# A graph-network kernel whose dense stage opens with another order on VectorE and TensorE

### Which function is being tuned?

```python
def ref(h, src, dst, edge_attr, distances, atom_z, node_mult, W1, b1, W2, b2, emb, adaptW, gamma, beta):
    gate = silu(edge_attr @ W1.T + b1) @ W2.T + b2
    ei, ej = emb[atom_z[src]], emb[atom_z[dst]]
    gate = gate + sum(ei * (ej @ adaptW.T), axis=-1, keepdims=True)
    cw = where(distances < 6.0, 0.5 * (cos(pi * distances / 6.0) + 1.0), 0.0)
    mj = node_mult[dst]
    msg = gate * h[dst] * (cw * mj)[:, None]
    agg = segment_sum(msg, src, N)
    tot = segment_sum(mj, src, N)
    agg = agg / clip(tot, 1e-08, None)[:, None]
    x = h + agg
    mu = mean(x, axis=-1, keepdims=True)
    var = mean(square(x - mu), axis=-1, keepdims=True)
    return (x - mu) / sqrt(var + 1e-5) * gamma + beta

out = layernorm(x + ref(x, ...))
```

### What does the change do?

On VectorE the totals and reciprocals of tiles 2 and 3 (the third and fourth, counted from 0) move from turn 1 into turn 2. There the sum of squares of tile 0 and its inverse deviation now come first, then these totals and reciprocals, then the product of tile 2. In turn 3 the sum of squares of tile 1 comes ahead of the product of tile 3. On TensorE the beginnings of z tiles 0, 1 and 2 are issued together once the first total has been taken; before, the beginning of tile 0 was issued right behind the sparse stage and those of tiles 1 and 2 each ahead of the rest of its own tile. From tile 3 on nothing is changed.

```diff
--- before.py
+++ after.py
@@ -825,7 +825,7 @@
 
             def turn_t(n, f, on):
                 single = on(0) and f < 2
-                fresh = f % 2 == 1 and on(-1)
+                fresh = f % 2 == 1 and f >= 3 and on(-1)
                 pair = f >= 2 and f % 2 == 0 and on(0)
 
                 def total(k, g, a, b):
@@ -895,21 +895,28 @@
                         if f == 1:
                             V.tensor_copy(p_gam, gam[:, :, :]).then_inc(s_gam, 1)
 
-                if f in (2, 3):
+                def inverse():
+
+                    if on(2) or on(5):
+                        a, b = 0 if on(2) else CJ, 2 * CJ if on(5) else CJ
+                        dve.wait_ge(s_sd, n - 1)
+                        if f >= 4 and f - 4 < NST:
+                            dve.wait_ge(s_u, n - 3)
+                        if f >= 7:
+                            dve.wait_ge(s_o, n - 6)
+                            dve.wait_ge(s_op, n - 6)
+                        V.reciprocal(rs[f % 2][:, a:b, :], sd[:, a:b, :]).then_inc(s_rs, 1)
+
+                if f == 2:
+                    sums()
+                    inverse()
+                    total(n, f, 0, 2)
+                    invert(n, f, 0, 2)
                     product()
-                    sums()
                 else:
                     sums()
                     product()
-                if on(2) or on(5):
-                    a, b = 0 if on(2) else CJ, 2 * CJ if on(5) else CJ
-                    dve.wait_ge(s_sd, n - 1)
-                    if f >= 4 and f - 4 < NST:
-                        dve.wait_ge(s_u, n - 3)
-                    if f >= 7:
-                        dve.wait_ge(s_o, n - 6)
-                        dve.wait_ge(s_op, n - 6)
-                    V.reciprocal(rs[f % 2][:, a:b, :], sd[:, a:b, :]).then_inc(s_rs, 1)
+                    inverse()
                 if fresh:
                     total(n + 1, f + 1, 0, 2)
                 if single:
@@ -1050,17 +1057,27 @@
 
 
 
-            def turn_t(n, f, on):
-                if not on(4):
-                    return
-                k, q, w = n - 4, (f - 4) % TRING, (f - 4) % ZRING
-                if f - 4 >= ZRING:
+            def begin(k, f):
+
+                w = f % ZRING
+                if f >= ZRING:
                     pe.wait_ge(s_o, k - (ZRING - 1))
                     pe.wait_ge(s_op, k - (ZRING - 1))
                     pe.sem_inc(s_pe, 1)
                 for a, b in SPLIT:
                     mm(row_z(w, a, b), ones[:, :], bet_k[:, :, :].broadcast_to([BK, b - a, H]), start=True, stop=False)
                     mm(row_z(w, a, b), identf[:, :], xc[:, bass.ds(k * CJ + a, b - a), :], start=False, stop=False)
+
+            def turn_t(n, f, on):
+                if not on(4):
+                    return
+                k, q, w = n - 4, (f - 4) % TRING, (f - 4) % ZRING
+                if f == 4:
+                    pe.wait_ge(s_rm, 1)
+                    for g in range(ZRING):
+                        begin(g, g)
+                elif f - 4 >= ZRING:
+                    begin(k, f - 4)
                 pe.wait_ge(s_vs, k + 1)
                 pe.sem_inc(s_pe, 1)
                 for a, b in SPLIT:
```

### What did one profiled run look like?

The page is one execution under the profiler, slowest core; times in us unless marked ns, Lnnn a source line. Parts: engine busy times, 40 slices in busy tenths (PEclk is TensorE's granted clock), DMA queues, the critical chain, the costliest instruction groups (busy, mean ns, idle before and its releaser), DMA issues.

```text
span 872.4 us, 13894 instructions
## 1 busy us (share of the span) xinstructions
PE 646.7 (74%) x3490; PEld 501.7 (58%) x3490; DVE 709.5 (81%) x2424; ACT 477.1 (55%) x1316; POOL 713.9 (82%) x544
## 2 busy tenths in 40 slices
PE   0576786686866757668778587578519999999996
PEld 0466676675755757667677476567404555555553
DVE  5583999898989889889888587568847999999995
ACT  0545555444444454445445243244116999999996
POOL 7778888888888888888888878877659999999993
PEclk9975766767667686776655555555758999999999
DMA  7997444445444444454443434342253555555532
GB/s 238 405 409 202 92 92 83 81 86 87 87 87 86 76 68 82 86 88 87 87 86 55 83 51 87 51 69 15 11 154 121 185 184 190 177 194 178 196 116 114
DMA packets 76103, 107.44 MB, mean 123 GB/s; under 512 B 36978, under 2 KB 55938, under 8 KB 74242
## 3 DMA queue, kind: packets, MB, share of 16 engines
q1 hardware_dynamic: 40416, 95.55, 32.8%
q0 software_dynamic: 34496, 10.06, 15.6%
q10 hardware_dynamic: 1122, 1.04, 0.4%
HBM read 62.32 MB, written 44.29 MB: 122 GB/s over the span
## 4 chain that ended last, share of the span: by engine, by line
POOL 33%; PE 25%; DMA 17%; issue 13%; DVE 9%; ACT 1%; ACTq 0%; SPq 0%; POOLq 0%; DVEq 0%
POOL sums L457 25%; DMA sums<-arena 11%; POOL arena L443 8%; PE ps L1072 7%; PE ps L1063 7%; PE ps L1067 7%; DMA arena<-in_attr 3%; PE ps L1062 2%; DVE arena L717 2%; DVE ps L700 1%; DVE ps L761 1%; DMA bet<-in_beta 1%; DMA arena<-in_table,arena 1%; DVE ps L778 1%; DMA arena<-sums 1%
## 5 line engine op out<-in xcount | busy, mean ns | idle before, releaser
L457 POOL DMA_INDIRECT sums<-arena x196 | 309.8, 1580 | 69.7 <-issue 58.2
L443 POOL DMA_INDIRECT arena<-in_table,arena x196 | 194.7, 994 | 59.8 <-issue 50.3
L1014 PE MATMUL ps<-arena 128*128 128x196 bf16 x784 | 131.7, 358 | 59.0 <-ACT arena L515 58.9
L1027 PEld LDWEIGHTS ps<-arena 128*128 128x128 f32 x980 | 161.6, 252 | 14.6 <-DVE arena L807 6.4
L1027 PE MATMUL ps<-arena 128*128 128x50 f32 x980 | 155.3, 329 | 6.1 <-DVE arena L807 6.1
L1014 PEld LDWEIGHTS ps<-arena 128*128 128x128 bf16 x784 | 109.7, 144 | 72.8 <-ACT arena L515 65.2
L515 ACT ACTIVATE arena<-arena 128x512 bf16<-128x512 int32 x196 | 130.0, 716 | 27.9 <-DMA arena<-in_attr 14.8
L580 ACT ACTIVATE arena<-ps,rs 128x48 f32<-128x48 f32 x536 | 107.8, 334 | 7.2 <-DVE arena L927 6.0
L522 ACT ACTIVATE arena<-ps,arena 128x512 bf16<-128x512 f32 x49 | 33.6, 686 | 141.3 <-PE ps L972 141.3
L542 ACT ACTIVATE arena<-ps,arena 128x48 f32<-128x48 f32 x196 | 60.6, 389 | 90.3 <-issue 82.2
L717 DVE SCALAR_TENSOR_TENSOR arena<-arena 128x128 f32<-128x128 int32 x196 | 99.7, 546 | 0.0
(11 more groups left out here) (115 smaller groups left out, 1114.4 us busy)
## 6 DMA issues: line engine op xcount, KB each, us to landing
sums<-xc SPq DMA_DIRECT2D x14, 1400.0 KB, 23.8
out<-arena SPq DMA_DIRECT2D x45, 408.0 KB, 2.4
xc<-in_x SPq DMA_DIRECT2D x44, 408.0 KB, 4.5
arena<-in_src_row SPq DMA_DIRECT2D x49, 256.0 KB, 3.3
arena<-sums SPq DMA_DIRECT2D x45, 225.0 KB, 2.6
arena<-sums SPq DMA_DIRECT2D x45, 200.0 KB, 2.4
arena<-in_attr SPq DMA_DIRECT2D x49, 80.0 KB, 4.0
arena<-in_table,arena POOLq DMA_INDIRECT x196, 4.2
```

Of the source, the lines that this page charges most:

```text
L443: pool.indirect_dma_start(tg[r][:, t, :], None, table, bass.IndirectOffsetOnAxis(ap=cols[:, g:g + 1], axis=0)).then_inc(s_tg[r], 16)
L457: pool.indirect_dma_start(sums, bass.IndirectOffsetOnAxis(ap=idx[r][:, t:t + 1], axis=0), agg[q][:, t, :], None, compute_op=ALU.add).then_ ...
L1014: last = mm(p_look[g][:, b * ZW:(b + 1) * ZW], above[f % 2][:, k, t * P:(t + 1) * P], zdiff[:, k, :], start=(k == 0), stop=(k == ZK - 1))
L1027: last = mm(p_agg[:, k * S:(k + 1) * S], mk[:, o:o + P], rhs[:, t, :], start=(t == k), stop=(t == C - 1))
```

### How fast was the old version?

| what | value |
|---|---|
| median of three executions | 872.72 us (870.72 to 872.73) |
| the profiled execution | 874.54 us, its span 872.4 us |
| mean granted clock of TensorE | 0.743 |
| first load of sums for the dense stage issued | 639.80 us |
| first total on VectorE (L838) | 642.54 us |
| 640 to 650 us: busy PE, DVE, ACT, POOL; granted clock | 0.00, 5.99, 0.88, 3.81 us; 0.50 |
| 650 to 660 us: the same | 7.72, 6.19, 4.16, 9.16 us; 0.50 |
| 760 to 820 us: the same | 59.83, 54.98, 56.35, 58.66 us; 1.00 |

### What happened to the run time?

New time over old: 0.9955, so close to no change.

The changed kernel took 870.65 us (median of 12 runs, 866.17 to 871.66) against 873.83 us for the kernel before (12 runs, 870.72 to 875.78). The ratio is 0.9955, with a 95% interval of 0.9939 to 0.9972: 3.9 us less, between 2.4 and 5.3. (The ratio is not that of the medians: these differ by 3.2 us, and the means by 3.7.) The forecast was 868.9 us and a gain of 3.8 us.

What follows compares the result with a forecast made beforehand. TensorE was taken to bound the dense stage from 668 us (busy 59.83 of 60 us); z tile 3 beginning 4.3 us earlier, less 0.5 us, left 3.8 us: 868.9 us, between 866.8 and 871.6, chances 0.74 faster, 0.21 within 0.3%, 0.05 slower.

Steps and rivals of the forecast that it cites:

- Tile 0's sum first: VectorE, dense stage: tile 0's sum of squares starts near 647.1 us, not 648.99; GpSimd's gamma step ends 1.7 us sooner.
- The later product of tile 2: VectorE: tile 2's product ends about 650.5 us instead of 649.1, costing GpSimd some 0.2 us of waiting.
- TensorE at full clock in tile 0: TensorE, after three beginnings in formerly idle time: tile 0's last matmuls take 1.37 us, not 3.06, 1.7 us more gained.
- Beginnings of tiles 1 and 2 out of the way: TensorE: these beginnings no longer stand between GpSimd and TensorE, so GpSimd sets the pace; no separate time given.
- GpSimd's pace: First dense tiles: 1.56 + 1.91 + 1.10 = 4.57 us a tile; tile 2's gamma step ends at 662.6 us.
- what was given back: First dense tiles: 0.5 us of the gain expected back, as GpSimd and TensorE run with next to no margin.
- forecast 4.3 us on TensorE: TensorE: tile 3 begins at 664.0 us, behind tile 2's last matmuls, 4.3 us ahead of 668.31.
- The rival that the prediction named: TensorE falls to half clock, builds z tiles 0 to 5 at twice the time; near 874 us, no chance of its own.

### Why was the prediction right?

**The main cause.** The first three tiles of the dense stage end 3.6 to 3.8 us sooner: 22.0 us from the first total to the beginning of z tile 3 in two traces, where the kernel before took 25.6 to 25.8 us in three. Behind that point nothing changed (203.8 to 204.1 us in every trace), since TensorE is the busiest engine there and is hardly ever idle (59.8 of 60 us busy from 760 to 820 us, before and after). So the head start went into the time undiminished: a ratio of 0.9955, and 0.9963 when repeated, which are 3.9 and 3.2 us of 873. The larger part of it is VectorE's order, which brings GpSimd's work on tile 0 forward by 1.8 us and so takes away a wait of 1.02 us that TensorE had within tile 0. With that order alone the same stretch took 23.6 and 22.6 us in two traces (2.1 and 3.1 us less), and the kernel took 0.9957 and 0.9970 of the time before. With TensorE's part alone it took 23.9 us in one trace (1.8 us less), with a ratio of 0.9991 that does not tell it from no gain. The parts overlap: together they reach 22.0 us, and not the sum of both.

**Tile 0's sum first, 1.7 us for GpSimd.** The prediction had GpSimd's scaling of tile 0 start 1.9 us sooner and its gamma step end 1.7 us sooner. Measured from the first total they came 1.96 and 1.81 us sooner. The old order had put a wait for the loads of tiles 2 and 3, their totals and the product of tile 2 ahead of a sum whose input had been ready for 2.0 us. The later product of tile 2 was expected to keep GpSimd waiting for 0.2 us, and did so for 0.1. This step was right.

**TensorE at full clock in tile 0.** The prediction took the last matmuls of tile 0 at the full clock, 1.37 us instead of 3.06. They took 1.61, and the granted clock was 1.00 from 650 us on. The step was right in kind, with 1.45 us in place of 1.7. Its worth in time is less: with the three beginnings made right behind the sparse stage and 12.86 us of idle time behind them, so that tile 0 ran mostly at half clock again, and all else as in the change, the stretch took only 0.24 us more. The Trainium skill, page "TensorE: Matmul & The Clock Gate", section "Loop structure matters more than you think", says that a kernel's loop nest decides whether its matmuls stay warm, that is, at the full clock; the traces agree, as the same four matmuls took 3.06 us before and 1.61 us where three beginnings had been put ahead of them.

**Beginnings of tiles 1 and 2 out of the way.** The prediction named this as a third thing that moves, and put no time on it of its own, since it let GpSimd set the pace. That was the right way to count. With both parts and TensorE's clock raised by throw-away work, but nothing moved, the stretch took 22.04 us; with the work moved but the clock at half until the last matmuls of tile 0, it took 22.27. With neither, that is with VectorE's order alone, it took 22.6 and 23.6. Either effect by itself comes within 0.24 us of the whole change, and adding them up would have given too much.

**GpSimd's pace and what was given back.** Three instructions of a tile were added to 4.57 us; gamma steps followed each other in 4.44, so that tile 2's ended 19.7 us behind the first total and not 20.1. The last matmuls of tile 2 ended 21.48 us behind it, against 21.5 forecast: GpSimd was 0.35 us sooner than forecast, and from its last step to the end of these matmuls it took 1.76 us and not 1.4, so that two small errors cancelled, which is luck. The 0.5 us that the prediction gave back, without a sum, has the right size by luck too, as it has another reason than the one it named: TensorE waited 0.55 us for ScalarE, which squared tile 4 behind GpSimd before it wrote out tile 0 and so freed the z buffer. The prediction did not have ScalarE in this path. Of the forecast 4.3 us on TensorE, 3.74 were left.

**What it missed.** It did not see that VectorE's order by itself helps TensorE's clock. With that order TensorE has no wait of 1.02 us between the mean terms and the last matmuls of tile 0, and its clock rose within or right behind these last matmuls, where it rose only in the beginning of tile 1 in all three traces before. From the mean terms of tile 0 to z tile 3 TensorE then took 15.1 and 14.1 us without a wait, and 16.7 to 17.1 us before. That is why VectorE's order alone gave 2.1 and 3.1 us, where 1.2 to 1.4 had been expected of it before it was run alone, and why less was left for the TensorE part. The rival that the prediction named, a clock that falls back to half between short bursts, did happen, though not in the changed kernel: with TensorE's part alone TensorE waited up to 2.46 us, and its clock was 0.50 for 2 us. It cost nothing there, because GpSimd still ended later. The price that this rival named, the whole head start, was not seen in any trace.

What stays open is how much the TensorE part adds to VectorE's order in time: 0.5 and 1.6 us by the traces, while the timed runs of the two kernels cannot be told apart.

### What carries over to other kernels?

Where two engines take turns in setting the pace, count a change from the chain that ends last in that stretch, and do not add up what each engine saves: here each of two ways to speed up TensorE came within 0.24 us of both together. In an in-order stream, look for an instruction whose inputs are ready but which stands behind a wait for a later tile's load; here moving it ahead cost GpSimd 0.1 us of waiting and brought its chain forward by 1.8 us. Where the stages ahead vary between executions by as much as the change is worth, measure from an event behind them: two traces here differed by 5.5 us of span, of which 3.74 were the change.

### What did the runs show of the hardware?

The first total of the dense stage came between 640.58 and 644.23 us, and between 642.54 and 644.23 in three traces of the same kernel; from it to the beginning of z tile 3 the three agreed within 0.14 us, and from there to the end of the span all ten traces lay between 203.8 and 204.1 us. So what spreads these traces lies ahead of the first total or comes from the edits.

TensorE's clock did not rise at a fixed time behind its first matmul. It rose within the beginning of tile 1 in the kernel before, with a wait of 1.02 us in between, and within or right behind the last matmuls of tile 0 where that wait was gone. With TensorE's part alone it fell from 1.00 to 0.50 behind waits of 1.56 and 2.46 us between bursts of 1.6 us, and did not fall in the changed kernel with waits of 1.10, 1.37, 1.01 and 1.46 us.
